# Attention values with the turned probabilities as stationary tile, in fp32

## The diff under test

The 16 turned blocks of a head are kept in fp32 (`pt`, four banks' worth); ScalarE copies banks 0 and 2, VectorE banks 1 and 3. A 128 x 128 block of `pt` is the stationary tile, and the 64 columns of V, in fp32 too, are the moving one: 16 matmuls of 64 columns a head, with queries in the partitions of the result. VectorE multiplies that result by the reciprocal row sums of its partitions, and a transpose of two heads (`rb`) brings it into the layout of the output product. The low halves of P and V, the copies of the value bank, GpSimd's additions and the widened reciprocals go away. The tables of places and the order of the steps of a head are new: the four turns of a head come ahead of its values, and VectorE's and ScalarE's steps are five a head.

```diff
             def transposes(b, h, kt):
...
-                    pe.wait_ge(pt_lo_done, TT * H * b + n - 1)
+                    pe.wait_ge(pt_copied[kt % 2], 2 * (H * b + h) + kt // 2)
...
             def values(b, h, kt):
                 if kt == 0:
-                    pe.wait_ge(pv_copied, H * b + h)
+                    pe.wait_ge(o_done, H * b + h)
...
-                pe.wait_ge(pt_lo_done, TT * H * b + TT * h + kt + 1)
-                nc.tensor.matmul(ps_v[:], v_st[:, kt, h, :], pt_hi[:, kt % 2, :], start=kt == 0, stop=False)
-                nc.tensor.matmul(ps_v[:], v_st[:, kt, h, :], pt_lo[:, kt % 2, :], start=False,
-                                 stop=kt == TT - 1).then_inc(pv_done, 1)
+                pe.wait_ge(pt_copied[kt % 2], 2 * (H * b + h) + (kt // 2 + 1))
+                for t in range(TT):
+                    ins = nc.tensor.matmul(ps_v[:, t * DH:(t + 1) * DH], pt[:, kt, t * P:(t + 1) * P], v_st[:, kt, h, 0:DH],
+                                           start=kt == 0 and t == 0, stop=kt == TT - 1 and t == TT - 1)
+                ins.then_inc(pv_done, 1)
...
                 for h in range(H):
+                    place(h, 0)
+                    next_scores(h, 0)
+                    place(h, 1)
                     transposes(b, h, 0)
-                    place(h, 1)
-                    next_scores(h, 0)
                     place(h, 2)
                     transposes(b, h, 1)
...
                     transposes(b, h, 2)
                     place(h, 5)
+                    transposes(b, h, 3)
+                    place(h, 6)
                     values(b, h, 0)
-                    place(h, 6)
-                    transposes(b, h, 3)
+                    place(h, 7)
                     values(b, h, 1)
...
-            def pt_his(b, h, kt):
+            def pt_copy(b, h, kt):
                 n = TT * h + kt
                 act.wait_ge(t_ready, TT * H * b + (n + 1))
-                if n >= 2:
-                    act.wait_ge(pv_done, TT * H * b + (n - 1))
-                nc.scalar.activation(pt_hi[:, kt % 2, :], ps_t[:, kt % 2, :], ACT.Copy).then_inc(pt_hi_done, 1)
-
-            def copy_pv(b, h):
...
+                if TT * H * b + n >= TT:
+                    act.wait_ge(pv_done, TT * H * b + (n - TT + 1))
+                nc.scalar.activation(pt[:, kt, :], ps_t[:, kt % 2, :], ACT.Copy).then_inc(pt_copied[0], 1)
...
-            def pt_los(b, h, kt):
...
-            def rinvs(b, p):
...
+            def pt_copy(b, h, kt):
...
+                nc.vector.tensor_copy(pt[:, kt, :], ps_t[:, kt % 2, :]).then_inc(pt_copied[1], 1)
+
+            def scale(b, h):
+
+                dve.wait_ge(exp_done, TT * H * b + TT * (h + 1))
+                nc.vector.reciprocal(rinv[:, h, :], rsum[:, h, :]).then_inc(rinv_done, 1)
+                dve.wait_ge(pv_done, TT * H * b + (TT * h + TT))
+                dve.wait_ge(rinv_done, H * b + (h + 1))
+                nc.vector.tensor_tensor(o_tok[h // 2 % 2][:, :, h % 2, :],
+                                        ps_v[:, 0:TT * DH].rearrange("p (t d) -> p t d", d=DH),
+                                        rinv[:, h, :].unsqueeze(2).broadcast_to([P, TT, DH]), ALU.mult).then_inc(o_done, 1)
...
                 elif what == "rb":
                     p = key[1]
-                    dve.wait_ge(u_summed, HP * b + (p + 1))
-                    nc.vector.tensor_tensor(at[:, p, :], ps_m[:], ua[:], ALU.mult).then_inc(done["rb"], 1)
+                    nc.vector.tensor_copy(at[:, p, :], ps_m[:]).then_inc(done["rb"], 1)
...
-            def add_parts(b, p):
```

More of the change, by code:

```diff
@@ L72 @@
 PE_PLACES = [
-    {3: [('qk', 0, 0, 2)], 6: [('rb', 7)], 8: [('out', 1, 0)], 9: [('qk', 0, 1, 2)]},
-    {2: [('v', 0, 1)], 6: [('qk', 1, 0, 2)], 9: [('qk', 1, 1, 2)]},
-    {5: [('out', 1, 1)], 8: [('out', 1, 2)]},
[6 rows of a table removed]
-    {8: [('out', 0, 0)]},
[3 rows of a table removed]
-    {6: [('out', 0, 2)], 8: [('out', 0, 3)]},
-    {2: [('v', 2, 0)], 5: [('qk', 1, 0, 1)], 8: [('rb', 6)], 9: [('qk', 1, 1, 1)]},
-    {8: [('v', 3, 0)]},
[16 rows of a table added]
 ]
 ACT_PLACES = [
[7 rows of a table removed]
-    {},
[5 rows of a table removed]
-    {},
-    {0: [('hi', 0, 1)], 2: [('v', 2, 0)], 4: [('qk', 1, 0, 1)], 7: [('qk', 1, 1, 1)]},
-    {7: [('v', 3, 0)]},
[16 rows of a table added]
 ]
 DVE_PLACES = [
[9 rows of a table removed]
[L118 to L124, removed]
+    {3: [('rb', 7)]},
+    {0: [('out', 1, 0), ('ln', 1, 0)], 2: [('out', 1, 1)], 3: [('ln', 1, 1)], 4: [('ln', 1, 2)], 5: [('ln', 1, 3)]},
+    {0: [('out', 1, 2)], 1: [('out', 1, 3)], 5: [('rb', 0)]},
+    {0: [('ln', 1, 4)]},
+    {0: [('ln', 1, 5)], 2: [('rb', 1)], 5: [('ln', 2, 0)]},
+    {0: [('hT', 0)], 3: [('ln', 2, 1)]},
+    {0: [('hT', 1), ('ln', 2, 2)], 1: [('ln', 2, 3), ('ln', 2, 4)], 2: [('c', 0)]},
+    {},
+    {0: [('look', 0)], 5: [('rb', 2), ('ln', 2, 5)]},
+    {0: [('c', 1)]},
+    {1: [('v', 0, 0)], 2: [('v', 1, 0)], 5: [('look', 1)]},
+    {0: [('rb', 3)], 2: [('out', 0, 0)], 4: [('rb', 4)]},
+    {1: [('out', 0, 1)], 5: [('rb', 5)]},
+    {1: [('out', 0, 2)]},
+    {3: [('rb', 6)], 4: [('look', 2), ('v', 3, 0)]},
+    {1: [('out', 0, 3)]},
 ]
@@ L220, in build @@
         xr = sb(keep, "xr", [P, TT, D])
-        ua = sb(keep, "ua", [P, S])
-        ub = sb(keep, "ub", [P, S])
+        o_tok = [sb(keep, f"o_tok{i}", [P, TT, 2, DH]) for i in range(2)]
         negmax = sb(keep, "negmax", [P, 2, TT])
@@ L225, in build @@
         rinv = sb(keep, "rinv", [P, H, TT])
-        rinv_b = sb(keep, "rinv_b", [P, TT, 2, DH])
         lnsb = sb(keep, "lnsb", [P, 2, DT])
@@ L234, in build @@
             k_st = sb(one, "k_st", [P, SLOTS, 2, S], F32R)
-            v_st = sb(one, "v_st", [P, TT, H, 2 * DH], F32R)
+            v_st = sb(one, "v_st", [P, TT, H, 2 * DH])
             ex = sb(one, "ex", [P, 2, TT, S])
@@ L238, in build @@
             wo = sb(one, "wo", [P, HP, D])
-            pt_hi = sb(one, "pt_hi", [P, 2, S], F32R)
-            pt_lo = sb(one, "pt_lo", [P, 2, S], F32R)
+            pt = sb(one, "pt", [P, TT, S])
             wqk_hi = sb(one, "wqk_hi", [P, 2, H * DH], F32R)
@@ L294, in build @@
         c_hi_done = sem("c_hi_done")
-        v_hi_done = sem("v_hi_done")
         rope_mul = sem("rope_mul")
@@ L305, in build @@
         t_ready = sem("t_ready")
-        pt_hi_done = sem("pt_hi_done")
-        pt_lo_done = sem("pt_lo_done")
+        pt_copied = [sem(f"pt_copied_{who}") for who in ("act", "dve")]
         pv_done = sem("pv_done")
-        pv_copied = sem("pv_copied")
-        u_summed = sem("u_summed")
         rinv_done = sem("rinv_done")
-        rinv_b_done = sem("rinv_b_done")
+        o_done = sem("o_done")
         chunk_loaded = sem("chunk_loaded")
@@ L512, in body @@
                 copy_w(b, 2)
+                load_look(b, 0, last)
                 moves(b, 0, 3)
+                load_look(b, 1, last)
                 if not first:
                     store_x1(b - 1)
-                load_look(b, 0, last)
+                moves(b, 1, 3)
+                if last:
+                    load_network()
                 if not first:
@@ L520, in body @@
                     load_xr(b)
[L521 to L524, removed]
                 if not last:
@@ L591, in fill @@
                     p = key[1]
-                    pe.wait_ge(rinv_b_done, HP * b + p + 1)
+                    pe.wait_ge(o_done, H * b + (2 * p + 2))
                     for t in range(TT):
                         ins = nc.tensor.transpose(ps[:, t * P:(t + 1) * P],
-                                                  rinv_b[:, t].rearrange("p h d -> p (h d)"), ident[:])
+                                                  o_tok[p % 2][:, t].rearrange("p h d -> p (h d)"), ident[:])
                 elif what == "out":
@@ L781, in misc @@
                     nc.scalar.activation(v_st[:, t, half * (H // 2):(half + 1) * (H // 2), 0:DH],
-                                         ps_m[:].rearrange("p (h d) -> p h d", d=DH), ACT.Copy).then_inc(v_hi_done, 1)
+                                         ps_m[:].rearrange("p (h d) -> p h d", d=DH), ACT.Copy).then_inc(done["v"], 1)
                 elif what == "x":
@@ L806, in prologue @@
                         act.wait_ge(rope_add, 2)
-                        nc.scalar.activation(hl_0[:, :, 0, :], rm_0[:, 0], ACT.Copy).then_inc(rope_hi, 1)
+                        nc.scalar.activation(hl_0[:, :, 0, :].bitcast(F32R), rm_0[:, 0], ACT.Copy).then_inc(rope_hi, 1)
                     act.wait_ge(ready["v"], t + 1)
                     nc.scalar.activation(v_st[:, t, 0:H // 2, 0:DH], ps_s[:, t, :].rearrange("p (h d) -> p h d", d=DH),
-                                         ACT.Copy).then_inc(v_hi_done, 1)
+                                         ACT.Copy).then_inc(done["v"], 1)
                 act.wait_ge(rope_lo, 2)
@@ L835, in next_exps @@
                         exps(b + 1, 0, pair)
[L837 to L841, removed]
```

(87 more changed lines are left out.)

## The computation

```python
# x: (8, 512, 256); H, DH = 16, 64
h = layernorm(x) * ln_scale + ln_bias
c_q, c_kv = h @ w_down_q.T, h @ w_down_kv.T                  # rank 128
q, k, v = (heads of c_q @ w_up_q.T, c_kv @ w_up_k.T, c_kv @ w_up_v.T)
q, k = rope(q), rope(k)
attn = softmax(q @ k.T / sqrt(DH))                           # per head 512 x 512
out = (attn @ v, heads side by side) @ w_out.T + x
x = layernorm(x + out)
g = silu((x @ w1.T) * s1) * ((x @ w2.T) * s2)                # 1024 wide
g = gelu((g @ h1.T) * sh1); g = gelu((g @ h2.T) * sh2)
return layernorm(x + (g @ w3.T) * s3)
```

## The kernel as it stood

| | before |
|---|---|
| median of 3 runs | 1822.85 us |
| profiled execution: its time, its span | 1821.63 us, 1819.7 us |
| busy: PE, PEld | 1721.1 us (95%), 1368.2 us (75%) |
| busy: DVE, ACT, POOL | 1157.0 (64%), 1235.2 (68%), 697.0 us (38%) |
| mean granted TensorE clock | 0.987 of full speed |
| chain that ended last, by engine | PE 61%, SPq 12%, DVE 9%, ACT 6%, issue 4%, DMA 4%, POOL 3% |

### One profiled run, no edit

The page is one execution under the profiler, slowest core; times in us unless marked ns, Lnnn a source line. Parts: engine busy times, 40 slices in busy tenths (PEclk is TensorE's granted clock), DMA queues, the critical chain, the costliest instruction groups (busy, mean ns, idle before and its releaser), DMA issues.

```text
span 1819.7 us, 25238 instructions
## 1 busy us (share of the span) xinstructions
PE 1721.1 (95%) x8513; PEld 1368.2 (75%) x8513; DVE 1157.0 (64%) x2082; ACT 1235.2 (68%) x2494; POOL 697.0 (38%) x500
## 2 busy tenths in 40 slices
PE   4899999999999999999999959899999999999997
PEld 3677767777777777777767737788888888888886
DVE  6777887887888887887887758424142433424142
ACT  3789888888889889888888857434354443434342
POOL 1667667667667666666766730000000000000000
PEclk8999999999999999999999989999999999999999
DMA  5554464464564564554554551500000000000000
GB/s 171 126 135 110 114 153 111 119 151 111 119 154 104 123 154 103 128 148 112 117 150 100 128 148 35 240 12 12 12 24 1 24 1 24 0 24 21 3 12 13
DMA packets 74641, 161.38 MB, mean 89 GB/s; under 512 B 18832, under 2 KB 32400, under 8 KB 73872
## 3 DMA queue, kind: packets, MB, share of 16 engines
q1 hardware_dynamic: 74128, 158.69, 34.3%
q10 hardware_dynamic: 384, 1.05, 0.3%
HBM read 50.61 MB, written 19.92 MB: 39 GB/s over the span
## 4 chain that ended last, share of the span: by engine, by line
PE 61%; SPq 12%; DVE 9%; ACT 6%; issue 4%; DMA 4%; POOL 3%; ACTq 0%; DVEq 0%
PE bank L1214 32%; SPq L415 7%; PE ps_t L641 5%; SPq L412 5%; PE ps_s L628 5%; PE ps_m L600 4%; PE ps_v L654 3%; DVE pt_lo L876 3%; PE bank_y L1214 3%; POOL hl L402 3%; PE ps_v L655 3%; PE ps_m L587 2%; DVE negmax L870 2%; ACT pt_hi L747 2%; DMA k_st<-hl 2%
## 5 line engine op out<-in xcount | busy, mean ns | idle before, releaser
L876 DVE TENSOR_TENSOR pt_lo<-ps_t,pt_hi 128x512 fp32r<-128x512 f32 x512 | 343.8, 685 | 129.0 <-ACT pt_hi L747 125.7
L747 ACT ACTIVATE pt_hi<-ps_t 128x512 fp32r<-128x512 f32 x512 | 298.1, 599 | 90.3 <-PE ps_t L641 63.2
L738 ACT ACTIVATE ex<-ps_s,negmax 128x512 f32<-128x512 f32 x512 | 347.5, 690 | 9.1 <-DVE negmax L870 7.8
L641 PE MATMUL ps_t<-ident,ex 128*128 128x128 f32 x2048 | 311.5, 275 | 7.7 <-DVE pt_lo L876 4.3
L870 DVE TENSOR_REDUCE negmax<-ps_s 128x2 f32<-128x1024 f32 x256 | 311.0, 1215 | 3.9 <-PE ps_s L628 3.9
L641 PEld LDWEIGHTS ps_t<-ident,ex 128*128 128x128 f32 x2048 | 248.1, 141 | 86.8 <-DVE pt_lo L876 21.7
L628 PE MATMUL ps_s<-k_st,q_st 128*128 128x512 f32 x1024 | 300.0, 415 | 4.5 <-DMA k_st<-v_st 4.5
L1320 ACT ACTIVATE whole<-bank,sc 128x512 f32<-128x512 f32 x128 | 88.0, 688 | 281.7 <-PE bank L1214 281.7
L654 PE MATMUL ps_v<-pt_hi,v_st 128*128 128x512 f32 x512 | 242.8, 474 | 19.4 <-DVE pt_lo L876 18.1
L402 POOL TENSOR_TENSOR hl<-rm,hl 128x1024 fp32r<-128x1024 f32 x61 | 147.1, 2411 | 225.6 <-ACT hl L770 225.6
L1214 PE MATMUL bank<-act_b,w_r 128*128 128x512 f32 x1024 | 233.4, 389 | 0.0
(11 more groups left out here) (151 smaller groups left out, 2417.9 us busy)
## 6 DMA issues: line engine op xcount, KB each, us to landing
k_st<-hl SPq DMA_DIRECT2D x496, 128.0 KB, 2.4
q_st<-hl SPq DMA_DIRECT2D x496, 64.0 KB, 2.0
w_dram<-wf SPq DMA_DIRECT2D x16, 512.0 KB, 4.0
xn<-wf SPq DMA_DIRECT2D x16, 512.0 KB, 4.0
w_r<-w_dram SPq DMA_DIRECT2D x2, 4096.0 KB, 16.0
xn<-x SPq DMA_DIRECT2D x8, 512.0 KB, 4.1
xr<-x SPq DMA_DIRECT2D x8, 512.0 KB, 4.4
x_dram<-xr SPq DMA_DIRECT2D x8, 512.0 KB, 3.2
```

The source lines that it names most:

```text
L641: ins = nc.tensor.transpose(ps_t[:, kt % 2, t * P:(t + 1) * P], ex[:, h % 2, t, kt * P:(kt + 1) * P], ident[:])
L738: nc.scalar.activation(ex[:, h % 2, t, :], ps_s[:, t, :], ACT.Exp, bias=negmax[:, h % 2, t:t + 1], accum_out=rsum[:, h, t:t + 1]).then_inc ...
L747: nc.scalar.activation(pt_hi[:, kt % 2, :], ps_t[:, kt % 2, :], ACT.Copy).then_inc(pt_hi_done, 1)
L876: nc.vector.tensor_tensor(pt_lo[:, kt % 2, :], ps_t[:, kt % 2, :], pt_hi[:, kt % 2, :].bitcast(F32), ALU.subtract).then_inc(pt_lo_done, 1)
```

## A guess before measuring

TensorE was taken as the nearest limit in the attention: values 1.3 us more a head, 0.7 of it out of waiting, 0.65 staying, times 128 heads about 80 us, the rest unchanged; 1,900 us predicted, between 1,785 and 1,945.

## Timing with the edit

Change in run time: +7.2%.

The changed kernel takes 1952.03 us (median of 4 runs, 1950.42 to 1957.87) against 1822.74 us before: slower, ratio 1.0716 with a 95% interval of 1.0694 to 1.0739. The profiled execution's span is 1956.1 us against 1819.7; it is the longest of the four executions, so its spans lie some 6 us above the median. The granted clock is the same (0.986 and 0.987).

The account below looks back on a forecast made before the run.

Parts of the forecast that it names:

- The step that said what bounds: Attention: TensorE, 97% busy, is the nearest limit; ScalarE and VectorE won't limit after the change; weight loads set the values' pace.
- The side it warned of: Values matmuls: loads and passes overlap down to about 0.06 us; values 1.9 us, 1,770 us total; faster by over 0.2%: 0.27.
- The step that mis-sized the load: Values matmuls on TensorE: 32 passes a head at 0.1 us each take 3.2 us, 1.3 more than before.
- The step that mis-sized the waiting: Attention before the change: some 0.9 us of each 8.7 us head is waiting; 0.7 of the added work comes out of it.
- the 7.8 of work: One attention head before the change: TensorE's work at back-to-back spacings adds up to about 7.8 us.
- The step that gave the reason for the waiting: Attention: the 0.9 us a head is mostly waiting for the chain transpose, high half, low half, values, which the change halves.
- the chain through VectorE's subtraction: Attention: transpose, high half, low half, values; the subtraction takes 0.69 us, four times a head, and waits for ScalarE.

## Afterwards

### Why the kernel got slower, and by more than predicted

**The main cause.** The change made the kernel slower by more work on TensorE. The values (attention probabilities P times V) went from 8 matmuls of 512 columns a head (1.86 us) to 16 fp32 matmuls of 64 columns, each with two records and two weight loads: 32 loads of 128 stationary columns, 3.49 us in the timeline, 0.109 us a record. TensorE had no room for it: in the steady attention it is now busy 400.00 of 400 us, and the chain that ended last is TensorE for 94%. A head went from 8.58 to 9.66 us; times 128 that is 138.4 us, where the two profiled spans differ by 136.4.

**What sets the 0.109 us is the weight load.** With twice the moving columns in every values matmul the kernel took 1953.5 us, as without. With half the stationary columns and all else equal a record took 0.068 us, and the kernel 1807.5. With P and V in fp32r, one load a matmul in place of two, it took 1757.6. A fixed price per record is excluded by the second run, the moving columns by the first. The Trainium skill ("TensorE: Matmul & The Clock Gate", section "LDWEIGHTS (loading the stationary operand)") has a load's time as its columns divided by 1.2, in ns: 107 for 128 columns and 53 for 64. The trace's spacing agrees for 128 (109 ns a record), and the loads' durations differ by 54 ns for 64 columns (192 and 138); a record with 64 takes longer than the load alone by that rule, 68 ns, and there the load wasn't told from the pass.

**The step that said what bounds.** The prediction held TensorE to be the nearest limit, ScalarE and VectorE to limit nothing after the change, and the load, not the 64 columns, to set the pace. All three hold. The side it warned of, loads and passes overlapping down to 0.06 us a record, did not come: 0.06 us is near what 64 stationary columns cost, not 128.

**The step that mis-sized the load.** It took 0.1 us a record, though it had just read that a transpose with one load follows the last after 0.11. Measured were 0.109: 32 x 0.009 x 128 is 37 us more.

**The step that mis-sized the waiting.** It took 0.9 us of each head of before for waiting, and 0.7 as given back. The 0.9 came from 8.7 us a head, counted in a stretch to 1160 us when the last turn starts at 1143.6. Counted in the same way from 200 to 1000 us, 1512 turns or 94.5 heads, a head is 8.47 us, which leaves some 0.65 over the 7.8 of work. What was given back is the 1.63 us that the values grew by, less the 1.08 that the head grew by: 0.55 us, a difference and not a measurement by itself. So the share given back was near the forecast, and the waiting it was taken from was too large. Against 0.7 that is 19 us more. The two steps together are 56 us over the 1900 predicted; the profiled execution was 58 over, and the median, 1952, is 52 over and 7 past the end of the range.

**The step that gave the reason for the waiting.** The prediction laid it mostly to the chain through VectorE's subtraction. That falls: in the kernel before without the subtraction (1813.2 us) the attention was 4.0 us shorter, 0.03 us a head, and with the copies shared by ScalarE and VectorE as well (1798.8 us) 19.3 us, 0.15 us a head. The prediction read the chain's weight from 44.2 us of idle time ahead of the values' weight loads, 200 to 1160 us. That is idle time of the loads; ahead of the values' matmuls TensorE itself waited 5.4 us for the subtraction from 200 to 1000 us.

What gave the rest back stays open. The fp32r version of the change took 1757.6 us with four buffers and all turns ahead of the values, and 1865.7 with the old order and two buffers. But there the new tables of places were kept, and TensorE waited 33.8 us for work through the shared bank `ps_m` and 18.3 for the copies of the turned blocks, so order, buffers and tables aren't told apart. In the kernel before, the largest wait that TensorE shows is also one for `ps_m`: 14.2 us from 200 to 1000 us ahead of the projection of queries and keys, until VectorE had read the bank for the scaled result (8.9) or for V's low half (5.3). In the fp32r version it is 1.2 us. The new tables and the removed low half of V are thus a rival as near as order and buffers, untested, as are the removed copies of the value bank and GpSimd's sum.

### What to carry to other kernels

Before swapping the operands of a matmul, count the weight loads, not the columns: each one of 128 columns held TensorE for 0.109 us here, and 64 or 128 moving columns ran under it for nothing, while 512 (0.23 us) hid it. An fp32 matmul paid the load twice here, so dropping the low-half products turned 8 loads a head into 32. Work taken off engines that aren't the limit pays only if the limit's own work doesn't grow: here TensorE's values grew by 1.63 us a head and the rest of the change gave back 0.55. And take a period inside its stage: a stretch that ran 16 us past the last turn made 8.7 us a head of 8.47.

### What the runs showed that was not expected

- Removing 512 instructions of 0.69 us that TensorE's weight loads visibly waited for shortened the attention by 4 us of 1098. TensorE's own idle time from 200 to 1000 us even rose, from 25.8 to 31.9 us: the wait for the subtraction went, and one for the exponentials came. A wait in the profile names who came last, and here the next in line was close behind.
- A weight load lasts the same 192 ns in fp32 and fp32r, and in fp32r too 128 stationary columns with 64 moving ones follow each other at the pace of the fp32 records: 16 of them take 1.78 us, 0.111 us each.
- With the fp32r version put back to the old order and two buffers, under the new tables of places, the kernel lost 108 us, nearly as much as the whole loss of the change. Instructions that are the same in number and size can cost that much by when they come; how much of it is the order's, the buffers' or the tables', no run shows.
